# Retention inside a fused transformer layer: two visits per chunk instead of four, keys transposed by DMA, state kept as two-head blocks

### What is the reference?

```python
qkv = x @ Wqkv_w.T + Wqkv_b                     # x: (8, 2048, 1024)
q, k, v = heads(qkv)                            # 16 heads of 64
k = k * SCALE
g = sigmoid(gamma_raw)                          # one decay per head
def step(state, qkv_t):
    state = gb * state + einsum('bhi,bhj->bhij', v_t, k_t)
    y_t = einsum('bhij,bhj->bhi', state, q_t)
    return state, y_t
x = layernorm(x + y @ out_w.T + out_b)
h = silu(lin(x, w1)) * lin(x, w2)               # 1024 -> 4096
h = gelu(lin(h, h1)); h = gelu(lin(h, h2))      # 4096 -> 4096, twice
x = layernorm(x + lin(h, w3))                   # 4096 -> 1024
```

### Which lines change?

Each chunk has two visits instead of four: after `na` dense tiles the first half of the outputs and the second half of the scores; at the start of the next chunk the second half of the outputs, the state's update and the first half of the next scores. The keys' transposes leave TensorE: the sync engine's queue starts one DMA transpose (128 x 1024, bf16) per chunk into one of two SBUF buffers. The state in bf16 is stored as eight 128 x 128 blocks with two heads on the diagonal and zeros beside them, so that it is read by one full matmul for each pair of heads instead of two of 64 x 64. The first chunk doesn't read the state, and the last chunk doesn't update it. The bank of the transposed keys becomes a fourth bank for dense tiles. Decay tables are kept as one column per head and broadcast in the instruction.

```diff
-LEAD = (1, 1, 1, 0)
-FILLS = [[(2, 1, 2, 1), (2, 1, 2, 1), (2, 1, 2, 1), (2, 1, 1, 1)],
-         [(2, 2, 2, 2), (2, 2, 2, 2), (3, 2, 2, 2), (2, 2, 2, 2)],
...
+LEAD = (1, 0, 0, 0)
+FILLS = [[(3, 3), (3, 3), (3, 3), (3, 2)],
+         [(4, 4), (4, 4), (5, 4), (5, 4)],
...
+STEP_BANK = (0, 1, 2, 7)
...
+            def keys(c):
+
+                w, cl = c // 4, c % 4
+                if cl == 0:
+                    for i in range(8):
+                        q.wait_ge(*evac(AT[("qk", w, 8 + i)]))
+                if c >= 2:
+                    q.wait_ge(v_kw, c - 1)
+                q.dma_start_transpose(out=ktr(c).rearrange("p (c d) -> p c d", c=8), in_=kchunk(c)
+                                      ).then_inc(d_kt[c % 2], 16)
...
-            def ktrans(c):
-                if c == 0:
-                    t.wait_ge(d_cb, 16)
-                    for i in range(4, 8):
-                        t.wait_ge(*evac(AT[("qk", 0, 8 + i)]))
-                else:
-                    t.wait_ge(v_kw, c)
-                for pr in range(8):
-                    mm = t.transpose(KT[:, pr * 128:pr * 128 + 128], kw(c // 4, pr, (c % 4) * 128, 128), IDENT)
-                mm.then_inc(p_tr, 1)
-
             def yout(c, g):
+
                 w, cl = c // 4, c % 4
                 t.wait_ge(v_m, 2 * c + g + 1)
-                t.wait_ge(v_qt, c + 1)
-                if g == 0:
-                    t.wait_ge(s_sb, c + 1)
                 if 2 * c + g > 0:
                     t.wait_ge(s_y, 2 * c + g)
-                for i in range(4):
-                    pr = 4 * g + i
-                    for p0 in (0, 64):
-                        t.matmul(YB[p0:p0 + 64, i * 128:i * 128 + 128], sbt(c)[p0:p0 + 64, pr * 64:pr * 64 + 64],
-                                 qtil(c, pr * 128, 128)[p0:p0 + 64, :], start=(i == 0), stop=False,
-                                 tile_position=(p0, p0), skip_group_check=True)
+                if c > 0:
+                    t.wait_ge(v_qt, c)
+                    t.wait_ge(s_sb, c)
+                    for i in range(4):
+                        pr = 4 * g + i
+                        t.matmul(YB[:, i * 128:i * 128 + 128], sbt(c)[:, pr * 128:pr * 128 + 128],
+                                 qtil(c, pr * 128, 128), start=(i == 0), stop=False, skip_group_check=True)
...
                 for cl in range(4):
                     c = 4 * w + cl
-                    n0, n1, n2, n3 = FILLS[w][cl]
+                    if c > 0:
+                        yout(c - 1, 1)
+                        kvout(c - 1)
                     scores(c, 0)
-                    ktrans(c)
-                    for d in range(d, d + n0):
+                    na, nb = FILLS[w][cl]
+                    for d in range(d, d + na):
                         dense(d)
                     yout(c, 0)
                     scores(c, 1)
-                    for d in range(d + 1, d + 1 + n1):
-                        dense(d)
-                    kvout(c)
-                    for d in range(d + 1, d + 1 + n2):
-                        dense(d)
-                    yout(c, 1)
-                    for d in range(d + 1, d + 1 + n3):
+                    for d in range(d + 1, d + 1 + nb):
                         dense(d)
                     d += 1
...
             def kscale(c):
-                v.wait_ge(p_tr, c + 1)
+                v.wait_ge(d_kt[c % 2], 16 * (c // 2 + 1))
                 if c > 0:
                     v.wait_ge(p_kv, c)
-                v.tensor_tensor(KTW[:, 0:512], KT[:, 0:512], WUP[:, 0:512], ALU.mult)
-                v.tensor_tensor(KTW[:, 512:1024], KT[:, 512:1024], WUP[:, 512:1024], ALU.mult).then_inc(v_kw, 1)
+                v.tensor_tensor(KTW.rearrange("p (h d) -> p h d", h=16), ktr(c).rearrange("p (h d) -> p h d", h=16),
+                                WUP[:, :, None].broadcast_to((128, 16, 64)), ALU.mult).then_inc(v_kw, 1)
...
             def state_cast(c):
-                s.wait_ge(v_st, c + 1)
-                s.copy(sbt(c + 1), SF).then_inc(s_sb, 1)
+                s.wait_ge(v_st, c)
+                to = sbt(c).rearrange("p (c d) -> p c d", c=8)
+                sf = SF.rearrange("p (c d) -> p c d", c=8)
+                s.copy(to[0:64, :, 0:64], sf[0:64])
+                s.copy(to[64:128, :, 64:128], sf[64:128]).then_inc(s_sb, 1)
```

More of the change, by code:

```diff
@@ L36 @@
 FIRST_BLOCKS = ((0, 1), (1, 1), (2, 2), (4, 2), (6, 2))
-PRE_BANK = (3, 4, 7, 0, 1, 2, 5, 6)
+PRE_BANK = (0, 3, 4, 1, 2, 7, 5, 6)
+STEP_BANK = (0, 1, 2, 7)
 def q_tiles(w):
@@ L72, in tile_order @@
         else:
+            first[-1] -= 1
             tiles += op + u0[:8] + stat + u0[8:24]
@@ L115, in build @@
     cfp = din("cfp", (128, NCF))
-    cbp = din("cbp", (128, 256), BF16)
+    cbp = din("cbp", (128, 128), BF16)
     yT = nc.dram_tensor("yT", [D, T], F32, kind="ExternalOutput").ap()
@@ L121, in build, with bank_no @@
     AT = {t: d for d, t in enumerate(TILES)}
-    BANK = [PRE_BANK[d % 8] if d < PRE else d % 3 if d < AFTER else (d - AFTER + 3) % 8 if d < TAIL else (d - TAIL) % 6 for d in range(NT)]
+    AFTER_BANK = (3, 4, 6) + tuple(STEP_BANK[(AFTER + i) % 4] for i in range(4)) + (5,)
+    TAIL_BANK = tuple(AFTER_BANK[(TAIL - AFTER + i) % 8] for i in range(8))
+    def bank_no(d):
+        if d < PRE:
+            return PRE_BANK[d % 8]
+        if d < AFTER:
+            return STEP_BANK[d % 4]
+        if d < TAIL:
+            return AFTER_BANK[(d - AFTER) % 8]
+        return TAIL_BANK[(d - TAIL) % 6]
+    BANK = [bank_no(d) for d in range(NT)]
     USE = []
@@ L150, in build @@
         GCC = e(nc.sbuf_tensor("GCC", [128, 16], F32))
+        GC = e(nc.sbuf_tensor("GC", [128, 8], F32))
+        WUP = e(nc.sbuf_tensor("WUP", [128, 16], F32))
         PS = [e(nc.psum_tensor(f"PS{i}", [128, 512], F32)) for i in range(8)]
@@ L164, in build @@
         d_x = [None, None, sem("d_x2"), sem("d_x3")]
+        d_kt = [sem(f"d_kt{i}") for i in range(2)]
         d_wt = [sem(f"d_wt{i}") for i in range(4)]
         d_w3 = [sem(f"d_w3{i}") for i in range(4)]
-        p_dn, p_sc, p_tr, p_y, p_kv = sem("p_dn"), sem("p_sc"), sem("p_tr"), sem("p_y"), sem("p_kv")
+        p_dn, p_sc, p_y, p_kv = sem("p_dn"), sem("p_sc"), sem("p_y"), sem("p_kv")
         ev = [sem(f"ev{i}") for i in range(8)]
@@ L193, in qw, with kchunk, krow @@
             return R0a[:, o:o + n]
-        def kw(w, c, t0=0, n=512):
-            o = (w % 2) * 12288 + 4096 + c * 512 + t0
-            return R0a[:, o:o + n]
+        def kchunk(c):
+            o = (c // 4 % 2) * 12288 + 4096 + (c % 4) * 1024
+            return R0a[:, o:o + 1024]
+        def krow(w, pr):
+            o = (w % 2) * 12288 + 4096
+            return R0a[:, o:o + 4096].rearrange("p (l c t) -> p l c t", l=4, c=8)[:, :, pr]
         def vw(w, tt, i0, n):
@@ L213, in sbt @@
         def sbt(c):
-            o = 29696 + (c % 2) * 512
-            return R0a[:, o:o + 512]
+            o = 29696 + (c % 2) * 2048
+            return R0a[:, o:o + 1024]
         SF = R0f[:, 15360:15872]
-        GC = R0f[:, 15872:16384]
         def yw(w, c=0, n=512):
@@ L238, in build, with ktr @@
         DQ = R1f[:, 14336:15360]
-        WUP = R1f[:, 15360:16384]
+        def ktr(c):
+            o = 30720 + (c % 2) * 1024
+            return R1a[:, o:o + 1024]
         def xs(slot, c, n=512):
@@ L331, in _ @@
             q.dma_start(out=CBS[:], in_=cbp).then_inc(d_cb, 16)
-            q.wait_ge(p_dn, PRE)
+            def keys(c):
[7 more added lines that the diff above has]
+                                      ).then_inc(d_kt[c % 2], 16)
             for w in range(NW):
+                for cl in range(4 if w else 1):
+                    if 4 * w + cl < NCH - 1:
+                        keys(4 * w + cl)
                 for oc in range(8):
@@ L337, in _ @@
                     q.dma_start(out=r1(oc), in_=xw[w][:, oc * TW:(oc + 1) * TW]).then_inc(d_xr, 16)
+                if w == 0:
+                    for c in (1, 2, 3):
+                        keys(c)
             for n in range(4, 8):
@@ L432, in dense @@
                     n = tl[1]
+                    if n == 0:
+                        t.wait_ge(d_cb, 16)
                     if n in SUMMED:
@@ L471, in last_stat @@
                 if oc == 0:
-                    for b in (6, 7):
+                    for b in TAIL_BANK[6:]:
                         t.wait_ge(ev[b], seen[b])
@@ L487, in scores @@
                     t.wait_ge(v_m, 2 * c + g)
+                if cl == 0 and (w in (0, 3) or g == 1):
+                    for i in range(4 * g, 4 * g + 4):
+                        t.wait_ge(*evac(AT[("qk", w, 8 + i)]))
                 for i in range(4):
@@ L524, in yout @@
                         mm = t.matmul(YB[p0:p0 + 64, i * 128:i * 128 + 128], vw(w, cl, pr * 128 + p0, 64),
-                                      amat(g, (p0 // 64 * 4 + i) * 128, 128), start=False, stop=True,
```

(111 more changed lines are left out.)

26 lines of the change are left out of this document (8 added, 18 removed), and 4 rows, old and new, of the table FILLS.

### What did one profiled run look like?

The page is one execution under the profiler, slowest core; times in us unless marked ns, Lnnn a source line. Parts: engine busy times, 40 slices in busy tenths (PEclk is TensorE's granted clock), DMA queues, the critical chain, the costliest instruction groups (busy, mean ns, idle before and its releaser), DMA issues.

```text
span 2783.7 us, 32275 instructions; the slowest of 8 cores (2756.9 to 2783.7 us)
## 1 busy us (share of the span) xinstructions
PE 2755.9 (99%) x13792; PEld 1274.2 (46%) x13792; DVE 413.8 (15%) x644; ACT 424.7 (15%) x638; POOL 129.3 (5%) x245
## 2 busy tenths in 40 slices
PE   7999999999999999999999999999999999999998
PEld 2444444444444444444444444444444444444447
DVE  2466653200000000000001362100000000000006
ACT  3233422110000000000100221100000000011002
POOL 1000000000000000000000000000000000000000
PEclk8889999999999999999999999999999999999999
DMA  9434444544444444444444365644444444444451
GB/s 149 77 72 86 95 76 76 95 80 76 76 76 78 77 78 77 77 77 77 76 78 66 61 121 92 104 77 77 76 76 76 76 76 76 76 76 76 76 91 62
DMA packets 46076, 225.29 MB, mean 81 GB/s; under 512 B 4976, under 2 KB 7920, under 8 KB 25968
## 3 DMA queue, kind: packets, MB, share of 16 engines
q0 software_dynamic: 35344, 206.06, 46.3%
q1 hardware_dynamic: 10592, 17.17, 2.0%
HBM read 420.34 MB, written 8.39 MB: 154 GB/s over the span
## 4 chain that ended last, share of the span: by engine, by line
PE 98%; DMA 1%; DVE 0%; POOL 0%; issue 0%; ACT 0%; DVEq 0%; ACTq 0%; POOLq 0%
PE PS L465 71%; PE PS L450 16%; PE PS L413 3%; PE PS L430 2%; PE PS L421 2%; PE PS L560 1%; DMA R<-wv 1%; PE PS L441 0%; PE PS L524 0%; PE PS L518 0%; PE PS L490 0%; PE PS L504 0%; PE PS L536 0%; PE PS L556 0%; PE PS L436 0%
## 5 line engine op out<-in xcount | busy, mean ns | idle before, releaser
L465 PE MATMUL PS<-R,PB 128*128 128x512 bf16 (+1 forms) x9088 | 1935.3, 376 | 0.9 <-ACT R L868 0.9
L465 PEld LDWEIGHTS PS<-R,PB 128*128 128x128 bf16 x9088 | 889.2, 98 | 1046.3 <-issue 1.4
L450 PE MATMUL PS<-X1T,PB 128*128 128x512 bf16 x2048 | 445.1, 379 | 0.2 <-DVE R L649 0.2
L868 ACT ACTIVATE R<-PS,CFS 128x512 bf16<-128x512 f32 x256 | 175.9, 687 | 1577.1 <-PE PS L465 1577.0
L655 DVE SCALAR_TENSOR_TENSOR R<-PS,CFS,X1T 128x512 f32<-128x512 f32 (+1 forms) x40 | 25.8, 644 | 1937.2 <-PE PS L465 1937.2
L450 PEld LDWEIGHTS PS<-X1T,PB 128*128 128x128 bf16 x2048 | 199.5, 98 | 240.2 <-issue 0.7
L860 ACT ACTIVATE TMPA<-PS,CFS 128x512 f32<-128x512 f32 x128 | 87.7, 687 | 310.8 <-PE PS L450 301.9
L649 DVE SCALAR_TENSOR_TENSOR R<-PS,CFS,TMPA 128x512 bf16<-128x512 f32 x128 | 95.8, 750 | 257.4 <-PE PS L450 239.0
L413 PE MATMUL PS<-X1T,PB 128*128 128x512 bf16 x384 | 96.7, 408 | 0.0
L361 POOL DMA_DIRECT2D PB<-h2p x64 | 34.0, 531 | 850.2 <-PE PS L465 850.2
L361 POOL DMA_DIRECT2D PB<-h1p x64 | 34.0, 531 | 794.8 <-PE PS L465 743.8
(11 more groups left out here) (101 smaller groups left out, 605.7 us busy)
## 6 DMA issues: line engine op xcount, KB each, us to landing
PB<-h1p POOLq DMA_DIRECT2D x64, 1024.0 KB, 10.2
PB<-h2p POOLq DMA_DIRECT2D x64, 1024.0 KB, 10.2
PB<-w POOLq DMA_DIRECT2D x64, 512.0 KB, 6.3
PB<-w3p POOLq DMA_DIRECT2D x12, 1024.0 KB, 10.6
R<-xw SPq DMA_DIRECT2D x32, 256.0 KB, 5.7
yT<-R SPq DMA_DIRECT2D x28, 256.0 KB, 3.5
R<-outw POOLq DMA_DIRECT2D x6, 1024.0 KB, 11.2
PB<-wqk POOLq DMA_DIRECT2D x8, 512.0 KB, 35.8
```

Of the source, the lines that this page charges most:

```text
L450: mm = t.matmul(bank, pb[:, o:o + 128], xs(2 * tb + th, c), start=(c == 0), stop=(c == 7))
L465: mm = t.matmul(bank, pb[:, c * 128:c * 128 + 128], src, start=(c == 0), stop=(c == 31), skip_group_check=True)
L868: s.activation(h1b(ot, th) if kind == "h1" else ub(ot, th), bank, AF.Gelu, scale=cf("s1h" if kind == "h1" else "s2h", ot, 1)).then_inc(don ...
```

### How long did it take before?

| quantity | before |
|---|---|
| median of 3 runs | 2759.77 us (2759.49 to 2759.93) |
| the profiled execution, its own time | 2785.31 us |
| span of its slowest core, which the profile shows | 2783.7 us |
| TensorE busy | 2755.9 us (99%) |
| VectorE busy | 413.8 us (15%) |
| ScalarE busy | 424.7 us (15%) |
| share of TensorE in the chain that ended last | 98% |
| VectorE busy, 220 to 280 us | 40.74 of 60.00 us |
| TensorE busy, 220 to 280 us | 60.00 of 60.00 us |

### Did it help?

Run time went up by 0.95%.

The changed kernel took 2786.55 us (median of 4 runs, 2782.96 to 2789.22) against 2759.85 us for the kernel before: a ratio of 1.0095, 95% interval 1.0080 to 1.0111, so it is slower by 26.7 us.

The account below looks back on a forecast made before the run. TensorE was taken to bound the kernel throughout; 14.4 us over 16 chunks, about 1 us for a lower clock and 1 us for the first and last chunks summed to 16 us saved, giving 2744 us, range 2738 to 2757.

Parts of the forecast that it names:

- TensorE bounds the kernel, so the time falls by what leaves it.: Whole kernel: TensorE busy for all 60 us between 220 and 280 us, so its removed work is saved unless it newly waits.
- The sum of 16 us: Whole kernel: 0.90 us per chunk, 14.4 us over 16 chunks, plus about 1 us for clock and 1 us for end chunks.
- the keys' transposes: Each chunk: eight transposes leave TensorE, saving 0.46 us from one start to the next.
- the state reads: Each chunk: four full matmuls at 0.23 us replace eight small ones at 0.34 us per half, saving 0.22 us.
- two visits fewer: Each chunk: an entry into retention costs dense matmuls about 0.11 us extra, so two fewer save 0.22 us.
- the 1 us for the first and last chunk: First chunk's state reads and last chunk's update go altogether, saving 1 us more.
- The 1 us for a low clock in the first chunks: First chunks: they ran at a lower granted clock, which adds about 1 us to the saving.
- the agreement of the busy times: TensorE's busy times, 10.5 us of transposes and a part of 13.7 us, were said to give the same sum.
- The DMA transposes land in time: Window starts: keys must land within some 9 us; plain loads of 256 KB took 5.7 us, so no wait was added.
- The way to the other side: Most chunks: 20 us transposes beside the weight stream stop TensorE, 3 us net lost each, about 2790 us; chance of slower 0.08.

### Why was the prediction wrong?

The main cause of the measured outcome: the second DMA transpose of the kernel (keys of chunk 1, 256 KB) was started at 70.45 us while 2 MB of residual loads and then 3 MB of weight and token loads were in flight. It took 58.6 us to land on the slowest core instead of the 3.0 us that one takes alone, VectorE and then TensorE waited for it, and that one wait of 42.6 us was more than the whole gain: with the transposes left out, and all else of the change in place, the kernel took 2739.87 us against 2759.99 us before. With only the order within the sync engine's queue changed, the four transposes of the first window ahead of the eight residual loads, the kernel took 2747.42 us against 2760.75 us for the kernel before (ratio 0.9951, 0.9935 to 0.9967), and so it is faster than before instead of slower.

- **"TensorE bounds the kernel, so the time falls by what leaves it."** Right. With the transposes left out altogether TensorE waited for no keys and the kernel took 2739.87 us, 20.1 us less than before.
- **The sum of 16 us, from the keys' transposes, the state reads and two visits fewer.** Right in kind and a little small, against 20.1 us. In a chunk of the third window before (core 0, from the transposes at 235.31 us to the next ones at 252.39 us), 64 dense matmuls at 0.215 us leave 3.32 us for retention. With all four transposes early, a chunk of the first window (core 7, 88.85 to 101.47 us) holds 48 dense matmuls and leaves 2.30 us. That is 1.02 us per chunk, not 0.90. State reads and visits together save 0.42 us where 0.44 was forecast, though not as described: the extra of 0.11 us per visit has gone from the dense blocks, and 0.09 us of it is paid in each of the two state reads (0.32 us for four full matmuls, not 0.23). What this part of the sum lacked is that the state's update now follows the outputs directly: the outputs' half ahead of it takes 0.25 us instead of 0.35 and the update 0.35 instead of 0.38.
- **Nothing was added for the start of the kernel.** On cores 2 to 7 the first chunk's scores started at 64.75 to 66.94 us before (mean 66.0), and on all eight cores at 62.20 to 64.03 us (mean 63.1) with the transposes left out. These 2.9 us, 16 times 1.02 us and the 1 us for the first and last chunk make 20.2 us. The constant tables that are loaded in that stage are smaller now (281.5 and 32 KB instead of 313 and 64 KB), but that they are the reason is not shown.
- **The 1 us for a low clock in the first chunks, and the agreement of the busy times.** The first was wrong: the low clock belonged to cores 0 and 1 of the profiled execution; cores 2 to 7 of before ran from 60 to 220 us at 1.00. The second (10.5 us for the transposes) was no confirmation, as busy times count overlaps: from start to start the transposes take 0.46 us per chunk, 7.4 us in all.
- **"The DMA transposes land in time", priced from plain loads of the same 256 KB on the same queue at 5.7 us.** This is the step that failed. It put the wait for the keys at nothing, and the runs showed 42.6 us of it in one place. 5.7 us was a median over 32 loads in four windows. In the one stretch that mattered, the first window, the engines already worked through 5 MB in the kernel before (3.14 MB from 60 to 76 us and 2.02 MB from 76 to 92 us on core 4). Plain copies of the same bytes in the same 256-byte pieces, put in the transposes' place, landed after 23.5 us and brought the kernel to 2760.9 us, no gain at all. Being transposes cost some 26 us more. Keeping one in flight at a time didn't help (2783.1 us; one alone took 53.0 us), so they don't hold each other up.
- **The way to the other side.** I priced it as transposes of 20 us each, several us lost in most chunks, and got 2790 us. That the size came out near 2786.55 us is luck, as the mechanism was right only by half: VectorE did wait in order for a late transpose, but in two chunks out of sixteen, and most of it for one transfer of 58.6 us. I gave it 0.08. The page of before has a DMA share of 9 tenths in its first slice, up to 70 us, and the first chunks' keys are due right behind it; that should have raised the chance:

```profile
DMA  9434444544444444444444365644444444444451
```

- **The worst core counts.** The waits ran from 14.1 us to 46.2 us over the eight cores, whose spans less their waits all lie within 2739.1 to 2742.2 us. Even the luckiest core, at 2753.7 us, had lost most of its gain.

On speed, the Trainium skill, page "Advanced Engine Details and Errata", section "X-Bar Transpose (TRN2)", states that transposing DMAs are as fast as regular ones. Alone the traces nearly agree: 3.0 us, where each of the two plain copies of half its bytes landed in 2.3 us. In the crowd they do not: 58.6 us against 23.5 us at the same place, and the measurement decides. The Trainium skill, page "DMA: Bandwidth & Descriptors", section "Rules for kernel authors", states in its row on transposes that corrupt each other's data that a transpose next to ordinary DMAs "needs nothing". No run here speaks against this for the data. For the time, a transpose next to 5 MB of loads needed another place in the queue: 2747.42 us there against 2786.55 us.

What stays open is why the long crawl appeared only with both sets of loads in flight and the residual loads ahead of the transpose. Without the 3 MB on GpSimd's queue, transposes behind the residual loads landed in 4.1 to 8.3 us; beside the 3 MB, with no residual loads ahead, they landed in 5.5 to 20.8 us; with both it took 24 to 58.6 us, and packets went on at 0.37 us each from 100 to 130 us. The traces don't say what a packet waits for, and the runs don't tell the order and the kinds of the loads from more bytes in flight. Nor was the last step made, moving the panel loads at the start of the fourth window. On core 2 of the run with all four transposes early, the wait there is 4.93 us, and from its end at 268.87 us to the next state read at 280.56 us TensorE needs about 2.4 us more than the same pieces take at full clock (an estimate from 0.35, 0.33 and 40 x 0.216 us). That is 7.3 of the 8.5 us between this core's 2745.6 us and the 2737.1 us that it took with the transposes left out.

### What carries over to other kernels?

A transfer that takes work off the busiest engine puts a deadline where none was. Price it not by the median landing of its likes but in the stretch where its first use is due, with every byte already in flight there, on the worst core. Put transfers with a near deadline ahead of those with a far one in the queue: here the residual loads were started at 65 us and first used at 160.6 us on core 2, and the swap turned 1.0095 into 0.9951. A wait of TensorE costs more than its length when the granted clock falls in it: some 2 us more here, after 3.6 us as after 42.6 us. A stand-in that moves the same bytes in plain form and a version without the transfer split such a loss in two runs.

### What did the runs show of the hardware?

- A DMA transpose of 128 x 1024 bf16 within SBUF landed in 3.0 us alone, in 8.0 us beside loads of a weight matrix, in 16.2 us (two of them) beside four panel loads, in 4.1 to 8.3 us behind 2 MB of residual loads, in 15.8 to 20.8 us beside 3 MB of loads started together, and in 24 to 58.6 us behind the residual loads and beside the 3 MB. It slows its neighbours too: three 1 MB loads went from 10.0, 11.3 and 16.0 us before to 24.5, 45.7 and 50.3 us.
- The recorded time of a 256-byte transposing packet was 0.021 us alone and 0.37 us in the crawl, where 33 GB/s were moved; the shares of the queues add up to 125% there, so this time can hold waiting.
- Four full 128 x 128 matmuls of 128 columns (0.32 us) cost nearly what eight of 64 x 64 do (0.34 us), but the dense block ahead of them loses its extra 0.11 us. Some 0.1 us was paid wherever matmuls on a part of the array followed full ones: 24 dense matmuls took 5.29 us ahead of such matmuls and 5.19 us ahead of full ones.
- TensorE's granted clock averaged 0.82 over the first 4 us of the long wait, was 0.50 over its further 38 us, averaged 0.72 over the 7 us from the restart and was 1.00 from then on. In the wait of 4.93 us it averaged 0.70 over the last 2.8 us, and 0.50 over the 3.2 us behind it.
